# Causal mask of a decoder layer: select on POOL after the exponential instead of mask products on TensorE

### What is the reference?

```python
scores = jnp.einsum('bqhd,bkhd->bhqk', q, k) * scale
causal = jnp.tril(jnp.ones((s, s), dtype=bool))
scores = jnp.where(causal[None, None], scores, jnp.finfo(scores.dtype).min)
probs = jax.nn.softmax(scores, axis=-1)
out = jnp.einsum('bhqk,bkhd->bqhd', probs, v).reshape(b, s, H)
```

### Which lines change?

The mask product of the scores is left out. POOL gets a step behind each pair of exponentials that sets the places of later keys to zero in the two diagonal blocks of each head, and the value products wait for that step (`past`) instead of for the exponentials (`fp`). The two products of a head are now each a group of its own. The two semaphores of the third norm's row scales are joined into one. The sequences of all engines and the assignment of PSUM banks are new.

```diff
@@ f_scores
                         mm(o[:, 0:SEQ], fstack["fk"][b][0:99, head, 0:P], fstack["fq"][b][0:99, head, :],
-                           start=True, stop=False)
-                        mm(o[:, SEQ:SEQ + P], fstack["fk"][b][0:99, head, P:SEQ],
-                           fstack["fq"][b][0:99, head, P:SEQ], start=False, stop=False)
-                        last = mm(o.rearrange("p (t n) -> p t n", t=T)[:, :, 0:P], ident16,
-                                  mask_k.unsqueeze(1).to_broadcast([P, T, P]), start=False, stop=True)
+                           start=True, stop=True)
+                        last = mm(o[:, SEQ:SEQ + P], fstack["fk"][b][0:99, head, P:SEQ],
+                                  fstack["fq"][b][0:99, head, P:SEQ], start=True, stop=True)
@@ f_values
-                pe.wait_ge(s["fp"], q + 2)
+                pe.wait_ge(s["past"], q + 2)
@@ l3m, l3b (DVE)
-                dve.wait_ge(s["rstd2"], b + 1)
+                dve.wait_ge(s["rstd2"], 2 * b + 2)
...
-                dve.wait_ge(s["rms3"], b + 1)
+                dve.wait_ge(s["rstd2"], 2 * b + 1)
@@ ln (POOL)
-                    inv_sqrt(rstd[b][:, 5, :], mv[b][:, i, :, 1], (1.0 + EPS, EPS * EPS)).then_inc(s["rms3"], 1)
+                    inv_sqrt(rstd[b][:, 5, :], mv[b][:, i, :, 1], (1.0 + EPS, EPS * EPS)).then_inc(s["rstd2"], 1)
@@ new on POOL
+            def past(b, n):
+                for i in range(2):
+                    q = 8 * b + 2 * n + i
+                    pool.wait_ge(s["fp"], q + 1)
+                    blocks = probs(f"f{n}", b, i)[:, :, :].rearrange("p a (k n) -> p a k n", k=2)[:, :, :, 0:P]
+                    gp.affine_select(blocks, blocks, [[0, 2], [0, 2], [1, P]], ALU.is_ge, 0.0, base=0,
+                                     channel_multiplier=-1).then_inc(s["past"], 1)
...
+                     **{f"f{n}": lambda b, n=n: past(b, n) for n in range(4)}, "ra": router}
@@ ORDERS, one of the five (all are new), and BANK_OF (most entries are new)
     "POOL": (
-        "aaabbbcccddd00000000000000a111111110000002222222233333333aa0000000bbb000000000000001111111111111"
...
+        "aaabbbcccddd00000000000000a111111110000002222222233333333aa0000000bbb111111010000000000000111111"
...
```

More of the change, by code:

```diff
@@ L80 @@
     "PE": (
[L81 to L84, removed]
+        "0000000aaaaaab0000001000200012312120b33b3001110cb00001011111111101100101122201000022222212211222"
@@ L85 @@
+        "120120cb0b20c2c31300321d1112333332132031200121310133231cc13300202d1132302d223d100100333030132020"
+        "12202dd32000222002113003102030130230032203000310300200210011110313132222221122113331133113131312"
+        "3121212132211212323121323332133113131231232332233232323222323233233333333333"
     ),
     "ACT": (
-        "00112233000000aaaaaab0000000000001210b23bbbb0001111c00000311111111101110101112222000000222222222"
-        "1222111102c00000cccc22233331d111123333332012221011333000000000000013331111123d2dddd2333221233233"
@@ L89 @@
-        "322122222200011111111111110020000200300322222222222220300330303003300000033333311111311311333333"
-        "3333333111122212211221122112211221311133222332332332233223322223333333333333"
+        "00112233000000aaaaaab00000000000012120b3bbbb0001111c00000111131111111100101112222000000222222122"
+        "2122211102c00000cccc22233331d1111233333320122201113330000000000000133311111322d233322dddd2133333"
+        "122211111111111112222220000020030032003003322222222222220300300330000000033333311111311311333333"
@@ L91 @@
+        "3333333111122212211221122122122111311133233223323322332233222223333333333333"
     ),
     "DVE": (
[L93 to L96, removed]
+        "aaabbbcccddd0000000000a10000020112200303312aa000010000b1b111103110000011111111112120000222211112"
@@ L97 @@
+        "2222222210001111122b0c00c22333222233300111133330222222311130333111003300c1133d222203333d00000303"
+        "333310001222222d00220011001100200003333222000003332210000100111110111322222223322211331131131133"
+        "3113112212211223122311322333313331112213312332233332222332332223333233333333"
     ),
     "POOL": (
-        "aaabbbcccddd00000000000000a111111110000002222222233333333aa0000000bbb000000000000001111111111111"
-        "111111222222222222111111111111112c20000cc2222233333333333322222222222222000000000000000000000000"
@@ L101 @@
-        "011113ddd333333333333333333331222211111111111111111111111120000000000000002222222222222222222222"
-        "2233333333333333333333333333333111111111111111222222222222222333333333333333"
+        "aaabbbcccddd00000000000000a111111110000002222222233333333aa0000000bbb111111010000000000000111111"
+        "111111222222222222111111111111112c20000cc2222233333333333302222222222222200000000000001111333333"
+        "3ddd33333333333333110002222000000001111111111112000000000000000222222222222211133331111111133333"
@@ L103 @@
+        "1111111111111112333333333222222222222222222222222233333333333333333333333333"
     ),
@@ L106 @@
         "3333333333333333aaaabbbbccccddddaa0000000000000000000b1111111111111111111b2222222222222222222cc0"
-        "0000000000000000000000000000000000003333333333333333333dd111111111112222222222211111111111111111"
-        "1111111112222222222222222222222222203333333333333333333333333333333333333123"
+        "0000000000000000000000000000000000003333333333333333333dd111111111112222222222201111111111111111"
+        "1111111111222222222222222222222222223333333333333333333333333333333333333123"
     ),
@@ L1608, in _ @@
                      **{f"{kind}_f": lambda b, kind=kind: difference(kind, b, 0) for kind in KIND},
-                     **{f"{kind}_m": lambda b, kind=kind: difference(kind, b, 1) for kind in KIND}, "ra": router}
+                     **{f"{kind}_m": lambda b, kind=kind: difference(kind, b, 1) for kind in KIND},
+                     **{f"f{n}": lambda b, n=n: past(b, n) for n in range(4)}, "ra": router}
             for step, b in SCHEDULES["POOL"]:
```

### What did one profiled run look like?

How to read it: one execution, slowest core, us unless ns; L and a number is a source line. 1 busy time by engine, 2 the same in 40 slices (tenths; PEclk the granted TensorE clock), 3 DMA queues, 4 the chain that set the end, 5 groups by cost and what they waited for, 6 DMA issues and landing times.

```text
span 439.1 us, 7578 instructions
## 1 busy us (share of the span) xinstructions
PE 391.0 (89%) x2768; PEld 277.8 (63%) x2768; DVE 285.6 (65%) x680; ACT 195.7 (45%) x321; POOL 113.5 (26%) x138
## 2 busy tenths in 40 slices
PE   7887994789789989998999989999897999999996
PEld 4664782547365746555566656776565768878884
DVE  2689639562986497377483657769925585755875
ACT  3353343354744378743647648422353511541210
POOL 1953224502141433405502346000116000100100
PEclk8899599799999999998999999999998999999999
DMA  8920600600000720157902787800006600000000
GB/s 301 419 90 2 114 7 12 133 1 1 1 1 0 151 54 1 39 109 150 139 1 68 139 173 129 146 0 4 3 25 134 84 0 4 7 21 1 0 24 26
DMA packets 21173, 29.80 MB, mean 68 GB/s; under 512 B 2768, under 2 KB 18448, under 8 KB 19472
## 3 DMA queue, kind: packets, MB, share of 16 engines
q1 hardware_dynamic: 21136, 29.31, 29.0%
HBM read 21.86 MB, written 7.34 MB: 67 GB/s over the span
## 4 chain that ended last, share of the span: by engine, by line
PE 70%; DVE 12%; ACT 7%; issue 5%; DMA 3%; SPq 1%; POOL 1%; POOLq 0%; DVEq 0%; ACTq 0%
PE pair L856 9%; PE outs L689 6%; PE pair L527 6%; PE pair L872 5%; PE last_bank L856 4%; PE pair L607 3%; DVE fmx L1371 3%; PE pair L670 3%; PE pair L639 2%; PE pair L805 2%; ACT probs L998 2%; PE last_bank L639 2%; PE pair L787 2%; PE pair L791 1%; PE pair L647 1%
## 5 line engine op out<-in xcount | busy, mean ns | idle before, releaser
L998 ACT ACTIVATE probs<-pair 128x1024 f32<-128x1024 f32 x64 | 63.7, 1022 | 22.6 <-PE pair L670 15.8
L856 PE MATMUL pair<-rows,w_experts 128*128 128x256 f32 x176 | 42.1, 384 | 0.0
L527 PE MATMUL pair<-rows,w_w_in 128*128 128x256 f32 x152 | 39.1, 415 | 0.0
L856 PEld LDWEIGHTS pair<-rows,w_experts 128*128 128x128 f32 x176 | 32.4, 190 | 6.0 <-issue 1.6
L689 PE MATMUL outs<-probs,xvals 128*32 128x256 f32 x512 | 34.5, 387 | 1.8 <-ACT probs L998 1.8
L1472 DVE SCALAR_TENSOR_TENSOR x<-pair,gates,x 128x256 f32<-128x256 f32 x50 | 21.9, 479 | 19.1 <-PE pair L872 19.1
L527 PEld LDWEIGHTS pair<-rows,w_w_in 128*128 128x128 f32 x152 | 31.1, 210 | 4.6
L1018 ACT ACTIVATE probs<-pair 128x768 f32<-128x768 f32 x32 | 25.4, 809 | 16.1 <-PE pair L791 8.7
L1178 DVE SCALAR_TENSOR_TENSOR conv<-pair,w_mixer,conv 128x255 f32<-128x255 f32 (+2 forms) x66 | 28.3, 476 | 5.6 <-ACT conv L936 4.8
L872 PE MATMUL pair<-w_experts,sg 128*128 128x256 f32 x116 | 29.9, 382 | 1.0 <-DVE sg L1451 0.9
L1371 DVE TENSOR_REDUCE fmx<-pair 128x4 f32<-128x1024 f32 (+1 forms) x24 | 27.7, 1218 | 1.6 <-PE pair L764 1.5
(11 more groups left out here) (298 smaller groups left out, 846.3 us busy)
## 6 DMA issues: line engine op xcount, KB each, us to landing
w_experts<-pack_experts SPq DMA_DIRECT2D x1, 3072.0 KB, 14.9
stack_fk<-scratch_fk SPq DMA_DIRECT2D x24, 128.0 KB, 4.3
stack_fq<-scratch_fq SPq DMA_DIRECT2D x24, 128.0 KB, 5.4
scratch_xk<-parts_xk SPq DMA_DIRECT2D x12, 128.0 KB, 4.9
stack_xk<-scratch_xk SPq DMA_DIRECT2D x8, 192.0 KB
scratch_xq<-parts_xq SPq DMA_DIRECT2D x12, 128.0 KB, 1.9
stack_xq<-scratch_xq SPq DMA_DIRECT2D x8, 192.0 KB
scratch_fk<-parts_xk SPq DMA_DIRECT2D x12, 128.0 KB, 2.9
```

The costliest lines, as they stand in the source:

```text
L527: last = mm(work(step, b, i)[:, f * SEQ:(f + 1) * SEQ], w_in[:, k, first + f * P:first + (f + 1) * P], xnT[b][:, k, :], start=k == 0, stop ...
L856: last = mm(work(f"e{e}", b, 0)[:, g * SEQ:(g + 1) * SEQ], gate_up[:, e, k, g, :], hT[b][:, k, :], start=k == 0, stop=k == KD - 1)
L998: run(probs(f"x{n}", b, i)[:, :, :].rearrange("p a n -> p (a n)"), pair(f"x{n}", b, i)[:, :], ACT.Exp, scale=float(XD) ** -0.5).then_inc(s ...
```

### How long did it take before?

| what | value |
|---|---|
| time, median of 3 runs | 438.79 us (438.43 to 445.33) |
| profiled execution, own time | 440.92 us |
| its span | 439.1 us |
| mean granted TensorE clock | 0.964 |
| PE busy | 391.0 us (89%) |
| PEld busy | 277.8 us (63%) |
| DVE busy | 285.6 us (65%) |
| ACT busy | 195.7 us (45%) |
| POOL busy | 113.5 us (26%) |
| chain that ended last | PE 70%, DVE 12%, ACT 7%, issue 5%, DMA 3% |

### Did it help?

The edit cost 4.1% of the run time.

The changed kernel takes 458.25 us (median of 4 runs, 453.29 to 462.68) against 438.61 us before: 1.041 times the time, 95% interval 1.035 to 1.047. The forecast was 432 us. Executions of one kernel differ in their granted clock: times are medians of all of them, while ratios and intervals compare only those within 1.5% of the fastest. In the table, time at the low clock is worked out as (1 - mean clock) x 2 x span, since the granted clock has two levels, 2.4 and 1.2 GHz.

What follows compares the result with a forecast made beforehand. The prediction took TensorE as the bound (busy 391.0 of 439.1 us): 438.8 - 7.0 = 431.8 us, with 1 to 2 us lost to the select and about as much won back. It expected 432 us, 8 in 10 between 426 and 438.

Steps and rivals of the forecast that it cites:

- 64 x 0.11 = 7.0 us: Causal attention of the fourth stage, on PE: 64 mask products removed, each holding back what follows by 0.11 us, gain 7.0 us.
- at most 1.27 us: Upper bound for one added POOL select over 128x512 elements, from POOL passes with two inputs that took 1198 to 1265 ns.
- just fits: Tight loop at 340 us: a select fits the 1.4 us between exponential and value products; 1 to 2 us lost elsewhere.
- The way to the other side: POOL comes late in every one of the 16 steps by 1.2 us, 19 us in all, making 451 us.
- At the granted clock of 1.00 that most of these stretches have: Clock of PE at which the 7.0 us gain from the mask products was summed, for most stretches of the causal attention.
- The new sequences may win about as much back: New sequences may regain about the 1 to 2 us lost to the select, since PE still has 48 us idle.
- 0.08: Predicted chance that the changed kernel is slower by over 2%; within 2% had 0.62, faster by over 2% 0.30.

### Why was the prediction wrong?

The change was forecast at 432 us, 1.6% faster, and took 458.25 us, 4.1% slower (interval 3.5 to 4.7%).

The main cause is TensorE's granted clock, which the prediction took as given. The profiled execution of the changed kernel had 66.7 us at 1.2 GHz and that of the kernel before 31.6 us; half of the difference, 17.5 us, is nearly all of the 17.9 us between their spans. The other executions say nearly the same. Span times mean clock, an estimate of the span at full clock, is 424.2 us in the mean for the changed kernel and 423.7 us for the kernel before, while the clocks are 0.917 to 0.945 and 0.967 to 0.988 (on another chip 0.945 to 0.968). Where both kernels had an execution at 0.945, the spans were 451.3 and 447.0 us. So about 1% of time is left to all else, and some 13 to 17 us of the 17.9 are the clock. That the waits of PE bring the clock down is shown by filling them: with 168 useless products put into eleven waits of the changed kernel, its ratio to the kernel before fell from 1.041 (interval 1.035 to 1.047) to 1.014 (1.001 to 1.027), though this kernel does only more.

Two parts of the change bring such waits, and either of them alone costs most of the loss. The new sequences and banks, put alone into the kernel before with the mask products kept, took 449.15 us against 438.80 us, 2.8% (interval 1.8 to 3.9%). In its profiled execution PE idled 7.5 us more than before; the waits of cross attention alone grew by 7.2 us. The select in place of the mask products, with the old sequences, took 451.33 us, 3.7% (2.4 to 5.0%); without select and mask products it was 437.13 us, and the causal stage had 34 us at 1.2 GHz with the select and 3.4 without. When 93 useless products were put into PE's waits of the kernel with the select, the clock was at 1.00 in all stretches with causal steps and the ratio fell from 1.037 to 1.003 (0.993 to 1.012). Both parts together cost 4.1%, less than their sum, so the loss cannot be shared out between them.

Point by point:

- "64 x 0.11 = 7.0 us" for the mask products: right as a price on PE, whose busy time fell by 7.1 us when they alone were left out. As a gain in time it was too large: 1.7 us in the medians with the old sequences, nothing with the new ones (449.10 against 449.15 us). In both cases PE idled 3 us more in the profiled executions, so part of the products had filled time in which PE would have waited anyway. By span times clock the gain was 5.4 and 4.0 us, and a somewhat lower clock took most of that. The Trainium skill, page "TensorE: Matmul & The Clock Gate", section "Back-to-back issue gap", gives the isolated gap of a product of N columns as N/2.4 + 2.5 ns at the high clock; an estimate by it is 109 ns for 256 columns. The trace agrees with 0.11 us from start to start.
- The select as "at most 1.27 us": it took 0.64 us in the median. The bound came from passes with two inputs. The Trainium skill, page "GPSIMD Engine Reference", section "Engine selection", says that operations with two inputs are held back by a shared read port and those with one are not; the trace agrees, with 1.2 us for differences of 512 elements and 0.64 us for the select.
- The latency of the select "just fits", with 1 to 2 us lost: the lateness itself was of about that size, PE idled 1.6 to 2.2 us more with the select than without. It came from the queue on POOL rather than from the select: in the changed kernel two selects started 1.2 us late behind an addition of the router, and PE waited 2.43 us. The way to the other side that the prediction named, a select late in every one of the 16 steps by 1.2 us, 19 us in all, did not come: PE waited for it twice, 3.0 us in all.

```profile
PE last_bank L803 <- POOL probs L1603: 3.0, 2, 2.4
```

- "At the granted clock of 1.00 that most of these stretches have": this step failed by the most. The clock was taken as given, so its change stood at nothing in the sum, and it was worth 13 to 17 us. It depends on the waits: PE was busy 4.15 of the 8 us before 352 us, and the next 16 us ran at a mean of 0.57.
- "The new sequences may win about as much back": this step failed too. Put in alone they cost 10 us in the medians; by span times clock 4.5 us of that are left (428.2 against 423.7 us), and the rest is again the clock. The sequences before could be read from the trace; the new ones could not be costed from it at all, and 0.08 was too small a chance for slower.

The Trainium skill, page "TensorE: Matmul & The Clock Gate", section "A second HAM failure mode: psum-queue depth-cycling", tells of a kernel in which frequent small idle gaps between groups of matmuls made the clock go to and fro between its two levels. The traces here agree: in the changed kernel the waits between 344 us and the fall at 352.9 us were of 1.41, 0.78 and 1.66 us, then came the one of 2.43 us in which the clock fell, and with the extra products the clock stayed at 1.00 there. The other fall in its causal stage, at 264 us, came in a single wait of 3.8 us for a transfer of cross attention, not for the select.

What stays open: how much the select adds on top of the new sequences. The medians say 9 us (458.25 and 449.10), but they were not measured side by side; the ratios are 1.041 (1.035 to 1.047) and 1.029 (1.020 to 1.039) and their intervals overlap. In these two profiles the time at 1.2 GHz behind the first causal exponential is alike (22 us), and the difference lies ahead of it (44 and 24 us), where both run the same instructions, so it is not the select's doing. How much of the 4.1% is such variation cannot be told from four executions; all four had a clock of 0.945 or less, and none of the fifteen executions of the kernel before whose clock is known had less than 0.945. So the clock part of the select is shown for the old sequences, by putting it in and by curing it. For the new ones it is shown only that filling waits, of the select and of others, gives back 2.7 points of the 4.1. The sequences and the PSUM banks were always changed together, and which steps of them bring the waits was not tried; nor were other places for the select. Whether the mask products, as work in waits of PE, kept the clock up a little stays open as well: without them it was 0.958 to 0.979 against 0.967 to 0.988.

### What carries over to other kernels?

On a kernel that is bound by TensorE, ask of a change what it does to PE's idle gaps before asking what it takes off PE's busy time: here 7 us of products taken away were worth 1.7 us, and two waits close together, of 1.66 and 2.43 us, led into 16 us at a mean clock of 0.57, which is about 7 us of time. Compare kernels by span times mean clock beside their times: it tells roughly whether the work or the clock has changed. Here it differed by 0.5 us in the mean, where the time was 4.1% longer. A change of the static order is a change of its own and has to be measured alone; this one hid a cost of 10 us in the medians behind an edit of a few lines. A pass on an engine that works in order is late by what stands ahead of it in its queue, so its place matters more than its length.

### What did the runs show of the hardware?

- Useless products can shorten a kernel. With 93 of them, 10 us of TensorE work at 0.11 us each, the kernel with select and old sequences went from 1.037 to 1.003 times the time of before.
- Where the clock falls differs between executions of one instruction stream. The changed kernel and the one without its select have the same program up to the first select at 252 us, and had about 44 and 24 us at 1.2 GHz up to there. With the old sequences and the select it was 44 us in one execution and 21 in another over the same instructions. The four executions of the changed kernel give 451.3, 455.6, 457.0 and 460.7 us of span at clocks of 0.945, 0.931, 0.927 and 0.917, in order; span times clock stays within 422.5 to 426.5 us.
- The kernel before had clocks of 0.967 to 0.988 on one chip and 0.945 to 0.968 on another, and medians of 438.80 and 446.29 us. Its span times clock was 423.7 and 423.0 us in the mean.
- An in-place select over 128x512 fp32 elements on POOL took 637 to 828 ns, 639 in the median.
